# A macaron block on one core: VectorE's second-batch sums and norm statistics spread over other units of attention

### What does this kernel compute?

```python
x = x + 0.5 * ffn(layernorm(x))       # 32 experts, top 4, and 16 small chunks; 1024 tokens, width 256
x = x + attn(layernorm(x))            # linear attention with decay and rope: 2 batches x 16 heads, 512 tokens, head 128
x = x + 0.5 * ffn(layernorm(x))

# ffn's result for a token is a weighted sum of the rows of its four experts:
y[t] = sum over k of w[t, k] * z[t, k]
# layernorm: (x - mean) / sqrt(var + eps), over the 256 values of a row
```

### Which lines change?

The sum of each of batch 1's tiles (four operations) is cut into two parts of two operations, issued in units (0, 1), (3, 4), (5, 7) and (8, 9); before, it was whole in units 1, 3, 5 and 7. Statistics of these tiles go from units 2, 4, 6, 8 to 1, 4, 7, 9, the normalisation from 3, 5, 7, 9 to 3, 5, 8, 11, the transposes from 4, 6, 8, 10 to 4, 6, 9, 12, and the copy and split from 5, 7, 9, 11 to 5, 7, 10, 12. For the second norm of batch 0 statistics go from units 17, 18, 19, 20 to 17, 17, 19, 20 and the normalisation from 18, 19, 20, 21 to 19, 19, 20, 21. The load of the last tile's rows is issued in round 6 of the queue's loop instead of round 4.

```diff
--- before.py
+++ after.py
@@ -399,14 +399,16 @@
             proj_at += [0 for p in projections(n, "query")] + [6 if n < H else 4 for p in projections(n, "behind")]
         proj_bank = [bank[a] for a in proj_at]
 
-        LATE_SUM_AT, LATE_STATS_AT, LATE_NORM_AT, LATE_TURN_AT, LATE_COPY_AT = 1, 2, 3, 4, 5
-        OUT_AT, STATS_AT, NORM_AT, TURN_AT, LOGIT_AT = [H + a for a in (0, 1, 2, 4, 5)]
+        LATE_SUM_AT = [(0, 1), (3, 4), (5, 7), (8, 9)]
+        LATE_STATS_AT, LATE_NORM_AT = (1, 4, 7, 9), (3, 5, 8, 11)
+        LATE_TURN_AT, LATE_COPY_AT = (4, 6, 9, 12), (5, 7, 10, 12)
+        STATS_AT, NORM_AT = [tuple(H + a for a in at) for at in ((1, 1, 3, 4), (3, 3, 4, 5))]
+        OUT_AT, TURN_AT, LOGIT_AT = [H + a for a in (0, 4, 5)]
         MEMBER_AT, RANK_AT, PICK_AT, HOT_AT, ID_AT = [H + a for a in (8, 9, 11, 12, 14)]
 
-        def early_tile(n, first):
-
-            i = (n - first) // 2
-            return [i] if (n - first) % 2 == 0 and 0 <= i < SB else []
+        def tiles_at(n, units):
+
+            return [i for i in range(SB) if units[i] == n]
 
         def early_pair(n, first):
 
@@ -544,8 +546,8 @@
                     sp.wait_ge(proj_mm, order.index(("q", H - 1)) + 1)
                     for c in range(2):
                         reload_chunk(c)
-                if n in (2, 4):
-                    load_late(sp, 1 + n // 2)
+                if n in (2, 6):
+                    load_late(sp, 2 + n // 6)
                 if n + 3 < UNITS:
                     load_q(n + 3)
                 if n + 1 < UNITS:
@@ -693,7 +695,7 @@
                 for p in projections(n, "behind"):
                     if p in rotated:
                         add_rotated(p)
-                for j in early_tile(n, LATE_COPY_AT):
+                for j in tiles_at(n, LATE_COPY_AT):
                     split_rows(pool, SB + j)
             more_second = moe_pool(pool, 1)
             pool.br("rest_pool")
@@ -910,12 +912,12 @@
                 for p in projections(n, "behind"):
                     if p in copied:
                         copy_projected(act_e, p)
-                for j in early_tile(n, LATE_NORM_AT):
+                for j in tiles_at(n, LATE_NORM_AT):
                     root(act_e, 1, SB + j)
-                for j in early_tile(n, LATE_COPY_AT):
+                for j in tiles_at(n, LATE_COPY_AT):
                     transposed(act_e, 1, SB + j, late_xT_ps, SB + j + 1)
-                if 0 <= n - NORM_AT < SB:
-                    root(act_e, 2, n - NORM_AT)
+                for i in tiles_at(n, NORM_AT):
+                    root(act_e, 2, i)
                 for i in early_pair(n, LOGIT_AT):
                     transposed(act_e, 2, i, early_xT_ps[i], i // 2 * 2 + 2)
                 act_e.wait_ge(pv_mm, n + 1)
@@ -935,10 +937,11 @@
             nc.switch_bb("end_act", parent=last)
 
 
-        def late_sum(dve, link, j):
-
-            dve.wait_ge(late_z_in[j % 2], 16 * (j // 2 + 1))
-            for k in range(TOP_K):
+        def late_sum(dve, link, j, part):
+
+            if part == 0:
+                dve.wait_ge(late_z_in[j % 2], 16 * (j // 2 + 1))
+            for k in range(2 * part, 2 * part + 2):
                 ins = nc.vector.scalar_tensor_tensor(x_sb[:, SB + j, :], late_z[j % 2][:, k, :], wgt[:, SB + j, k:k + 1],
                                                      x_sb[:, SB + j, :], ALU.mult, ALU.add)
                 if k < TOP_K - 1:
@@ -1380,16 +1383,18 @@
                 carry(n)
                 for p in projections(n, "behind"):
                     rotate(p)
-                for j in early_tile(n, LATE_NORM_AT):
+                for j in tiles_at(n, LATE_NORM_AT):
                     normalise(dve, 1, SB + j)
-                for j in early_tile(n, LATE_SUM_AT):
-                    late_sum(dve, link, j)
-                for j in early_tile(n, LATE_STATS_AT):
+                for part in range(2):
+                    for j in range(SB):
+                        if LATE_SUM_AT[j][part] == n:
+                            late_sum(dve, link, j, part)
+                for j in tiles_at(n, LATE_STATS_AT):
                     row_stats(dve, link, SB + j, 1)
-                if 0 <= n - STATS_AT < SB:
-                    row_stats(dve, link, n - STATS_AT, 2)
-                if 0 <= n - NORM_AT < SB:
-                    normalise(dve, 2, n - NORM_AT)
+                for i in tiles_at(n, STATS_AT):
+                    row_stats(dve, link, i, 2)
+                for i in tiles_at(n, NORM_AT):
+                    normalise(dve, 2, i)
                 for i in early_pair(n, LOGIT_AT):
                     top_values(dve, 1, i, i // 2 * 2 + 2)
                 for i in early_pair(n, LOGIT_AT):
@@ -1854,7 +1859,7 @@
                     output(n - 1)
                 for p in projections(n, "behind"):
                     project(p)
-                for j in early_tile(n, LATE_TURN_AT):
+                for j in tiles_at(n, LATE_TURN_AT):
                     if j >= 1:
                         pe.wait_ge(xnT_copied, TT + SB + j)
                     transpose_tile(pe, 1, SB + j, late_xT_ps)
```

### What did one profiled run look like?

One profiled execution on the slowest core, in us unless ns is written; L12 is line 12 of the kernel. 1 busy time (PEld: TensorE's weight loads), 2 busy tenths in 40 slices (PEclk: granted clock), 3 DMA queues, 4 the chain that ended last, 5 costly groups with the idle time before them and its releaser, 6 DMA issues.

```text
span 537.9 us, 10864 instructions
## 1 busy us (share of the span) xinstructions
PE 514.0 (96%) x3668; PEld 439.0 (82%) x3668; DVE 323.5 (60%) x924; ACT 174.0 (32%) x495; POOL 283.3 (53%) x301
## 2 busy tenths in 40 slices
PE   8888999999999998999999999999989999999986
PEld 7876887888777897989999999999967778776655
DVE  5864444444446798987576786789866634343342
ACT  4201222222324534344333443434344322222220
POOL 0035666665433766567565455556553477665320
PEclk9779999999999999999999999999999999999999
DMA  7979998688383223222224122322269285796347
GB/s 212 336 214 314 332 353 317 208 296 278 104 296 102 87 70 99 60 60 78 61 71 126 41 79 70 98 60 60 69 197 333 55 317 152 255 299 216 119 177 258
DMA packets 55516, 93.23 MB, mean 173 GB/s; under 512 B 7456, under 2 KB 38176, under 8 KB 55456
## 3 DMA queue, kind: packets, MB, share of 16 engines
q1 hardware_dynamic: 46240, 71.49, 41.1%
q0 software_dynamic: 6912, 18.88, 10.7%
q10 hardware_dynamic: 2304, 2.10, 1.1%
HBM read 79.86 MB, written 12.58 MB: 172 GB/s over the span
## 4 chain that ended last, share of the span: by engine, by line
PE 77%; DVE 8%; DMA 6%; issue 4%; POOL 3%; ACT 1%; SPq 1%; POOLq 0%; DVEq 0%
PE bank L1625 12%; PE bank L1620 9%; PE bank L1752 9%; PE bank L1806 7%; PE bank L1646 6%; PE bank L1644 6%; PE bank L1788 4%; PE bank L1763 4%; PE bank L1794 3%; PE bank L1572 3%; PE bank L1774 3%; DMA v_all<-z_dram 2%; PE bank L1452 2%; DMA decay_all<-xn_dram,ids 2%; PE bank L1634 2%
## 5 line engine op out<-in xcount | busy, mean ns | idle before, releaser
L597 POOL DMA_INDIRECT decay_all<-xn_dram,ids x72 | 69.8, 970 | 85.7 <-PE bank L1572 37.5
L608 POOL DMA_INDIRECT z_dram<-probs_all,dest x72 | 70.6, 980 | 46.8 <-ACT probs_all L840 32.3
L674 POOL TENSOR_TENSOR shared<-shared 128x512 f32<-128x512 f32 x39 | 50.2, 1287 | 43.0 <-DVE shared L1344 43.0
L1625 PE MATMUL bank<-w_ch_sb,oT_all 128*128 128x256 f32 x256 | 67.8, 387 | 0.0
L1752 PE MATMUL bank<-split_sb 128*128 128x512 f32 x240 | 64.4, 404 | 0.3 <-POOL split_sb L646 0.3
L832 ACT ACTIVATE rot<-bank 128x224 f32<-128x224 f32 x72 | 25.8, 358 | 113.5 <-PE bank L1625 113.5
L1620 PE MATMUL bank<-w_exp_sb,oT_all 128*128 128x192 f32 (+1 forms) x336 | 53.2, 330 | 2.9 <-ACT oT_all L802 1.8
L1806 PE MATMUL bank<-split_sb 128*128 128x256 f32 x384 | 53.7, 289 | 1.0 <-DVE split_sb L1366 1.0
L1625 PEld LDWEIGHTS bank<-w_ch_sb,oT_all 128*128 128x128 f32 x256 | 45.8, 190 | 8.9 <-issue 5.6
L1233 DVE TENSOR_TENSOR rot<-rot,bank 128x96 f32<-128x96 f32 x72 | 17.8, 247 | 55.2 <-ACT rot L832 55.1
L1806 PEld LDWEIGHTS bank<-split_sb 128*128 128x128 f32 x384 | 47.9, 190 | 1.7 <-POOL split_sb L575 1.5
(11 more groups left out here) (233 smaller groups left out, 1037.3 us busy)
## 6 DMA issues: line engine op xcount, KB each, us to landing
shared<-w_up_piece SPq DMA_DIRECT2D x32, 448.0 KB, 5.4
w_exp_sb<-w_exp SPq DMA_DIRECT2D x32, 384.0 KB, 5.9
shared<-w_down_piece SPq DMA_DIRECT2D x32, 256.0 KB
w_ch_sb<-w_ch SPq DMA_DIRECT2D x16, 384.0 KB, 6.1
shared<-z_dram SPq DMA_DIRECT2D x8, 512.0 KB, 5.6
wq_all<-wq SPq DMA_DIRECT2D x32, 128.0 KB, 2.1
decay_all<-decay SPq DMA_DIRECT2D x32, 128.0 KB, 2.2
wo_all<-wo SPq DMA_DIRECT2D x32, 128.0 KB, 2.1
```

Of the source, the lines that this page charges most:

```text
L597: pool.indirect_dma_start(out=xg[s], out_offset=None, in_=rows, in_offset=bass.IndirectOffsetOnAxis(ap=ids[late(t)][:, SEQ[l][t]:SEQ[l][t] ...
L608: pool.indirect_dma_start(out=z_dram[l][:, :], out_offset=bass.IndirectOffsetOnAxis(ap=dest[late(t)][:, SEQ[l][t]:SEQ[l][t] + 1], axis=0), ...
L674: nc.gpsimd.tensor_tensor(dst, rope_a[r % 2], rope_b[r % 2], ALU.add).then_inc(roped, 1)
L1625: ins = nc.tensor.matmul(h2[rows, :, MI:WI], xgT[s][:, k, rows], up_c[:, k * 2 * CI:(k + 1) * 2 * CI].rearrange("p (a n) -> p a n", a=2), ...
```

### What were the times without the change?

| | |
|---|---|
| median of 3 runs | 537.99 us (536.57 to 539.64) |
| the profiled execution's own time | 539.82 us |
| its span in the trace | 537.9 us |
| TensorE busy | 514.0 us (96%) |
| VectorE busy | 323.5 us (60%) |
| GpSimd busy | 283.3 us (53%) |
| ScalarE busy | 174.0 us (32%) |
| chain that ended last | TensorE 77%, VectorE 8%, DMA 6%, issue 4% |

### What was predicted before the run?

It took TensorE, busy nearly without a pause, to bound attention. Of its waits for VectorE 3.4 us go and 0.2 to 0.6 us come back, so about 3 us are won: 538.0 - 3.0 = 535.0 us, between 533.0 and 537.5.

### Faster or slower?

Change in run time: -0.79%.

The changed kernel took 535.24 us (median of 12 runs, 531.77 to 536.45), the kernel before beside it 538.89 us (12 runs, 536.57 to 542.56). The ratio of the times is 0.9921 with a 95% interval of 0.9900 to 0.9942: faster by 0.8%, or 3.1 to 5.4 us of the 538.89.

A forecast was written before the change was run, and what follows sets the result against it.

The forecast's parts named there:

- The mechanism: In attention, TensorE stands still for VectorE after units with a whole sum and normalisation; only these waits can be won.
- That a unit without a key leaves about 2 us, and only the overrun is paid for: Attention units without a key leave VectorE about 1.97 us before the output's split; half a sum with statistics takes at most 2.1.
- That 3.4 us of waits could be won: TensorE between 170 and 310 us: 2.4 us in three mask waits, 1.0 us in two waits for the output's low half.
- That overruns left in units 3, 5, 8 and 19 give back 0.2 to 0.6 us: Units 3 and 8 exceed by some 0.2 us each; 5 by more and 19 by at most 0.2, both covered.
- That no work is removed: Whole change: no work is removed or added, so the sum holds only waits won and overruns given back.
- That the gain reaches the end: From attention to the kernel's end: TensorE is busy to the end, so the about 3 us won reach it.
- The strongest way to the other side: TensorE waiting 2 us at unit 13's value projection and in overflowing units, VectorE for unit 0's load: about 541 us; slower 0.05.

### Why was the prediction right, and where its sum was off?

The forecast was 535.0 us (533.0 to 537.5), faster by over 0.5% as the likeliest case; measured were 535.24 us and a ratio of 0.9921. The mechanism held, one term was too small. That the two times lie 0.24 us apart is in part luck: the forecast took 3.0 us off a median of 538.0 us from three runs, while over 12 runs the kernel before has 538.89 us and the change 3.65 us, and the two differences nearly cancel.

**The main cause.** TensorE stood still after units in which VectorE had more extra work than its free 2 us. A whole sum behind a normalisation overran them in units 3, 5 and 7; halves do so only by 0.05 us in unit 8, in unit 0 (below) and in unit 5, where the key projection behind it covers the overrun. With the sums alone made whole again (and the load of the last tile's rows back in its old round), all else as changed, the time between attention's first and last mask rose from 211.37 to 214.50 us and the kernel took 537.45 us (0.9964 of the time before, where the full change has 0.9921). So 3.13 us of the 5.06 us won in attention hang on the halving; 1.08 us are the second norm's statistics and normalisation leaving unit 18, which rotates a key (that part alone: 14.67 to 13.59 us for units 18 and 19).

**That a unit without a key leaves about 2 us, and only the overrun is paid for.** Right. Two extra operations on VectorE cost nothing in unit 12, where it idled 1.98 us, and 1.34 us in unit 4, where the change leaves it no idle time. The forecast put half a sum with statistics at 2.1 us at most, which by its own 1.97 us need not fit; its rows allow 2.2 us (two times 0.78 us and 0.6 us), and the 2.2 us that it took in units 1, 4, 7 and 9 were paid nowhere.

**That 3.4 us of waits could be won.** This is the term that was mis-sized: it read the waits listed for TensorE as the whole price. TensorE's timeline of the kernel before, units 3 and 4 (start, duration, idle before), shows what the list leaves out:

```profile
198.99 1.06 PE L1763 MATMUL bank<-shared 128*128 128x128 f32 x8
199.88 0.83 PE L1774 MATMUL bank<-state_sb 128*128 128x128 f32 x6
200.74 1.67 PE L1806 MATMUL bank<-split_sb 128*128 128x256 f32 x12
202.24 0.38 PE L1458 MATMUL bank<-ident_sb,xn_sb 128*128 128x128 f32 x2
203.46 0.68 PE L1788 MATMUL bank<-probs_all,oT_all 128*128 128x128 f32 x4 [0.83 <-DVE probs_all L1351]
```

and of the changed kernel at the same place:

```profile
198.66 1.05 PE L1768 MATMUL bank<-shared 128*128 128x128 f32 x8
199.54 0.83 PE L1779 MATMUL bank<-state_sb 128*128 128x128 f32 x6
200.13 1.68 PE L1811 MATMUL bank<-split_sb 128*128 128x256 f32 x12
201.65 0.38 PE L1463 MATMUL bank<-ident_sb,xn_sb 128*128 128x128 f32 x2
201.87 0.63 PE L1793 MATMUL bank<-probs_all,oT_all 128*128 128x128 f32 x4
```

With nothing to wait for, the output's matmuls start 0.59 us after those of the states, though the row of these six is 0.83 us long; before, they started after 0.86 us, and the 0.27 us lost there appear in no list, since the record of the last matmul, whose end the profile models, covers them. At the mask, 1.00 us was lost (203.46 less 202.24, less the 0.22 us it takes undisturbed) and 0.83 us shown. Read in the same way, by starts, the stalls of units 4, 6 and 8 took 1.27, 1.11 and 1.41 us, and units 18 and 19 together became 1.08 us shorter: 4.9 us, not 3.4 us. The sum then closes on the 5.06 us measured in attention: 4.87 us, with 0.22 us of batch 1's last transposes and 0.30 us in units 1 and 2 (both below), less 0.17 us in unit 0, 0.05 us in unit 8 and 0.13 us in unit 28 (in this trace alone), make 5.04 us; the lengths from mask to mask alone add up to 5.05 us. The Trainium skill says, in "TensorE: Matmul & The Clock Gate", section "Step-by-step: what each phase is for", that the drain of one matmul overlaps the fill of the next, and that an isolated one can't hide it. The 0.83 us row with its successor 0.59 us after its start agrees.

**That overruns left in units 3, 5, 8 and 19 give back 0.2 to 0.6 us.** Too much for these units: 0.05 us in unit 8, nothing measurable in 3 and 19, and unit 5's overrun was covered by the key projection, as forecast. The total of 0.22 us lies in that range only through unit 0, which was to fit and did not. Its half sum took 2.05 us and not 1.2 to 1.6 us, and VectorE has less free time there than the 1.97 us taken for every unit without a key, as the kernel before shows in unit 0 (start, duration, idle before):

```profile
178.40 0.69 DVE L1366 TENSOR_TENSOR split_sb<-bank,split_sb 128x512 fp32r<-128x512 f32 x1 [1.66 <-ACT split_sb L924]
```

The stretch to the next mask grew by 0.17 us.

**That no work is removed.** True of the operations, not of their price. Batch 1's last transposes cost 0.22 us in unit 10 and 0.06 us in unit 12 (put there alone they took 0.24 us off attention), and 0.30 us went in units 1 and 2, where statistics left the unit that also rotates a key. Neither stood in the sum. The second was not run by itself, but the kernel with whole sums has it too (13.53 us for units 1 and 2, before 13.84 us), and up to unit 2 nothing but these statistics tells it from the kernel before.

**That the gain reaches the end.** Right: from the last mask to the end of the span both kernels take 147.4 us.

**The strongest way to the other side,** waits at the value projection of unit 13 and in the units that overflow, and VectorE waiting for the first sum's load in unit 0, didn't come about: from mask to mask units 12 and 13 took 6.19 and 7.74 us, as before (6.19 and 7.75 us), the overflows are the 0.22 us above, and the half sum of unit 0 began without idle time before it.

What stays open is the exact size in the measured time: the medians differ by 3.65 us, the interval allows 3.1 to 5.4 us, and the traces have 5.06 us in attention. In six traces the first mask came at 172.6 to 174.1 us and the part behind the last mask took 147.2 to 149.4 us; such differences outside the change are of the size of the gap.

### What carries over to other kernels?

Where a busy engine meets one helper per round, write down the helper's free time round by round and cut side work until each piece fits; about equal work cost 1.34 us in a full round and nothing in an empty one. Price a stall by the starts of the matmuls around it against an undisturbed round, not by the idle time listed, which showed 3.4 of 4.9 us. When the gain is below 1%, compare the lengths of rounds in the traces: units that the change does not touch agreed within 0.03 us from trace to trace (three of them within 0.16 us) where whole times varied by over 4 us.

### What did the runs show of the hardware?

The same operation on VectorE took very different times. The normalised rows (128x256) took 0.45 us in unit 3 and 1.12 us in unit 5 of the changed kernel. GpSimd's timeline of the changed kernel in unit 5 (start, duration):

```profile
208.59 1.00 POOL L682 TENSOR_TENSOR state_sb<-shared,decay_all 128x384 f32<-128x384 f32 x1
209.54 0.79 POOL L648 TENSOR_TENSOR split_sb<-shared,split_sb 128x256 fp32r<-128x256 f32 x1
```

and VectorE's at the same time:

```profile
208.61 1.12 DVE L1007 TENSOR_SCALAR xn_sb<-x_sb,mv,rstd 128x256 f32<-128x256 f32 x1
209.65 1.48 DVE L945 SCALAR_TENSOR_TENSOR x_sb<-state_sb,wgt,x_sb 128x256 f32<-128x256 f32 x2
```

The long one began 0.02 us after GpSimd's operation and ended 0.14 us after it; in unit 8 the same pair stands (228.64 us, 1.12 us, beside GpSimd's 228.61 us, 1.00 us). The short one of unit 3 began late in such an operation (196.81 us, beside GpSimd's 196.12 us, 1.00 us) and ended 0.14 us after it as well. Over all six traces, 38 normalisations in attention began beside an operation of GpSimd, and every one ended 0.14 to 0.16 us after that operation, having taken 0.45 to 1.13 us; the ten with none beside them took 0.41 us each. The Trainium skill, in "SBUF — State Buffer", section "Who interferes with whom", says that VectorE, in the two-port modes that a tensor_scalar can enter, and GpSimd contend for one shared pair of ports, and that the one that issues first holds it for its whole instruction while the other waits. The timing here agrees with it; no run took GpSimd's operation away, so the cause is argued from the times and not shown by an edit.

It matters for the sum, since the price of a piece depends on what GpSimd does at that moment. A half sum took 0.99 us in units 3 and 8, where GpSimd had no operation beside it, and beside operations of GpSimd 1.48 us in unit 5, 1.62 us in units 1, 4, 7 and 9 and 2.05 us in unit 0.
